# Routed expert tiles: the bias products of a pair of tiles stand in front of both tiles' weight products

### Which function is being tuned?

```python
flat = x.reshape(-1, 128)                      # 2048 tokens, in groups of 32 with one expert each
h = relu(flat @ Wi.T + bi)                     # HID = 256
for l in range(2):
    shared = h @ Ws[l, 0].T + bs[l, 0]
    routed = h @ Wr[l, e].T + br[l, e]         # e: the expert of the token's group of 32
    h = relu(shared + routed + h)
out = h @ Wo.T + bo
x = x + out
```

### What does the change do?

The bias matmul, with its wait on the bank, becomes a function of its own. For each layer it is now issued for both tiles of the pair, and then the weight products of both tiles are issued. The matmuls, their number and their operands are the same.

```diff
+            def bias(t, l):
+
+                i, b = t % CT, 3 + t % 2 * 2
+                use(b, "htt")
+                mm(bank[b][:, 0:HID], ohx[:, t // CT % 2, i * P:(i + 1) * P], bparts[:, l, :], start=True, stop=False,
+                   skip_group_check=True)
+
             def layer(t, l):
 
-                i, r, b = t % CT, t % 2, 3 + t % 2 * 2
-                o = bank[b][:, 0:HID]
-                use(b, "htt")
-                mm(o, ohx[:, t // CT % 2, i * P:(i + 1) * P], bparts[:, l, :], start=True, stop=False, skip_group_check=True)
+                r, b = t % 2, 3 + t % 2 * 2
                 ready(b - 1)
                 if l == 0 and t < 2:
                     pe.wait_ge(s_pair, 16 * 2 * GT)
@@
                 for l in range(L):
                     for t in pair:
+                        bias(t, l)
+                    for t in pair:
                         layer(t, l)
```

### Where does the old version spend its time?

How to read it: one execution, slowest core, us unless ns; L and a number is a source line. 1 busy time by engine, 2 the same in 40 slices (tenths; PEclk the granted TensorE clock), 3 DMA queues, 4 the chain that set the end, 5 groups by cost and what they waited for, 6 DMA issues and landing times.

```text
span 640.1 us, 13281 instructions
## 1 busy us (share of the span) xinstructions
PE 545.5 (85%) x5082; PEld 427.7 (67%) x5082; DVE 515.6 (81%) x907; ACT 372.2 (58%) x756; POOL 175.9 (27%) x186
## 2 busy tenths in 40 slices
PE   1876984999999999799998897999996756999985
PEld 1675972878775877766685575588786555566753
DVE  6799969997787857699949738899999898999420
ACT  1796893768885777685756836633421301565473
POOL 3301000075211100993522010121314000365741
PEclk9987995989998899998998999899999878899999
DMA  6484860022165156999599224020102844475750
GB/s 142 85 161 76 215 153 2 17 83 68 33 199 198 38 195 215 186 211 237 119 209 110 67 69 131 2 67 1 66 1 80 303 134 139 120 208 175 202 165 16
DMA packets 48857, 78.36 MB, mean 122 GB/s; under 512 B 5406, under 2 KB 24870, under 8 KB 48794
## 3 DMA queue, kind: packets, MB, share of 16 engines
q1 hardware_dynamic: 30714, 52.02, 26.0%
q0 software_dynamic: 15488, 22.02, 20.1%
q10 hardware_dynamic: 2592, 3.48, 2.0%
HBM read 80.61 MB, written 22.06 MB: 160 GB/s over the span
## 4 chain that ended last, share of the span: by engine, by line
PE 52%; DVE 26%; ACT 14%; issue 5%; DMA 1%; ACTq 1%; POOL 0%; SPq 0%; DVEq 0%
DVE arena L1633 15%; PE bank L698 11%; PE bank L710 11%; PE bank L627 10%; PE bank L863 5%; ACT arena L1137 5%; PE bank L824 2%; ACT maskT L1006 2%; PE bank L658 2%; PE bank L900 2%; ACT ysb L1089 1%; PE bank L808 1%; PE bank L576 1%; PE bank L603 1%; DVE arena L1489 1%
## 5 line engine op out<-in xcount | busy, mean ns | idle before, releaser
L483 POOL TENSOR_TENSOR x<-x,ysb 128x512 f32<-128x512 f32 x36 | 74.7, 2076 | 249.8 <-ACT ysb L1089 237.7
L1137 ACT ACTIVATE arena<-heads,nd 128x512 bf16<-128x512 f32 x176 | 112.0, 723 | 22.9 <-PE bank L627 22.3
L698 PE MATMUL bank<-hTc,arena 128*128 128x512 f32 x192 | 92.9, 638 | 5.6 <-ACT reg_c L1078 5.6
L1633 DVE SCALAR_TENSOR_TENSOR arena<-reg_b,nd,arena 128x1536 f32<-128x1536 f32 x48 | 92.0, 1979 | 0.0
L710 PEld LDWEIGHTS bank<-arena,reg_c 128*128 128x128 f32 x768 | 87.6, 192 | 4.8 <-issue 4.7
L710 PE MATMUL bank<-arena,reg_c 128*128 128x128 f32 x768 | 88.5, 275 | 0.0
L627 PEld LDWEIGHTS bank<-reg_b,arena 128*128 128x128 bf16 x1536 | 73.7, 99 | 7.1 <-DVE arena L1489 4.0
L1078 ACT ACTIVATE reg_c<-bank,b 128x512 f32<-128x512 f32 x96 | 65.0, 686 | 22.8 <-PE bank L698 22.6
L627 PE MATMUL bank<-reg_b,arena 128*128 128x99 bf16 x1536 | 74.9, 211 | 3.7 <-DVE arena L1489 3.7
L1089 ACT ACTIVATE ysb<-bank,comb 128x128 f32<-128x128 f32 x128 | 36.5, 367 | 65.0 <-PE bank L909 39.9
L1475 DVE TENSOR_TENSOR arena<-maskT,arena 128x2048 bf16<-128x2048 bf16 x36 | 50.4, 1401 | 27.4 <-ACT arena L1137 27.4
(11 more groups left out here) (195 smaller groups left out, 846.6 us busy)
## 6 DMA issues: line engine op xcount, KB each, us to landing
maskT<-routed_sums SPq DMA_DIRECT2D x48, 256.0 KB, 3.2
reg_c<-in_adj POOLq DMA_DIRECT2D x16, 512.0 KB, 7.9
arena<-in_w1T SPq DMA_DIRECT2D x16, 512.0 KB, 4.0
arena<-in_w2T SPq DMA_DIRECT2D x16, 512.0 KB, 4.9
routed_sums<-in_wsT SPq DMA_DIRECT2D x32, 256.0 KB, 5.6
routed_sums<-in_wrT POOLq DMA_DIRECT2D x32, 256.0 KB, 13.9
arena<-routed_sums SPq DMA_DIRECT2D x32, 256.0 KB, 3.0
routed_sums<-ident POOLq DMA_DIRECT2D x4, 1024.0 KB, 12.6
```

The costliest lines, as they stand in the source:

```text
L483: nc.gpsimd.tensor_tensor(xi, xi, ysb[:, e % 3, :].rearrange("p (t d) -> p t d", d=P), ALU.add).then_inc(s_acc, 1)
L698: mm(bank[b][:, :], w1[:, s, e % 2, c * P:(c + 1) * P], hTc[:, :], start=True, stop=True).then_inc(full[b], 1)
L1137: last = af(ind[:, q, b, j, :], sbc[:, h, :], ACT.Relu, bias=nd[:, q * QT + j, h:h + 1], scale=BIG)
L1633: last = v.scalar_tensor_tensor(p, row, nd[:, t, h:h + 1], p if h else maskT[:, t, columns], ALU.max, ALU.mult)
```

### What were the times without the change?

| what | value |
|---|---|
| time, median of 3 runs | 640.91 us (637.63 to 641.12) |
| time of the profiled execution | 641.88 us |
| its span | 640.1 us |
| mean granted TensorE clock | 0.942 |
| TensorE matmul (PE) busy | 545.5 us, 85% |
| TensorE weight load (PEld) busy | 427.7 us, 67% |
| VectorE (DVE) busy | 515.6 us, 81% |
| ScalarE (ACT) busy | 372.2 us, 58% |
| GpSimd (POOL) busy | 175.9 us, 27% |

### What was expected?

The prediction took alternating TensorE and ScalarE waits to bound the last 95 us. First layer 1.7 us plus second layer 0 to 0.8 us, less some loss to ScalarE, gave 2.0 us: 638.9 us, range 636.8 to 641.3.

### Did it help?

Change in run time: -0.41%.

| what | before | after |
|---|---|---|
| median of 20 runs each | 641.51 us (636.98 to 643.79) | 638.25 us (633.54 to 639.36) |
| ratio of the times | | 0.9959, 95% interval 0.9939 to 0.9978 |
| span of the profiled execution | 640.1 us | 636.5 us |
| mean granted TensorE clock | 0.942 | 0.942 |

What follows compares the result with a forecast made beforehand.

Steps and rivals of the forecast that it cites:

- The bias between the weight products costs 0.21 us of the chain.: Last 95 us: a bias product between the two tiles' weight products is on the chain and costs it 0.21 us.
- First layer: the second bias just fits into the wait for ScalarE.: TensorE's gap of about 0.2 us before the first weight product holds the second bias; 1.7 us saved over 8 times.
- Second layer: the second bias in front costs 0.11 us, and the later first tile is hidden.: Second bias delays the first weight product; evacuation hides under the second tile's products; 0 to 0.8 us saved in all.
- ScalarE, busy copying weights, takes some of it back.: Where ScalarE sets the pace, some of the 1.7 to 2.5 us is lost, so 2.0 us was taken.
- The sum.: Both layers' savings together: 1.7 to 2.5 us, taken as 2.0 us, for a time of 638.9 us.
- The forecast of a slower kernel: Second layer's delayed first tile delays its transpose 0.2 us in each of 8 pairs, first layer's gap full: about 642.5 us.

### Why was the prediction right, and the term in it that was too small?

The main cause of the measured gain: a bias product between the two tiles' weight products cost 0.36 us each time, and in front of them it costs nothing in the first layer and nothing or 0.10 us in the second. In the profiled executions the routed stage, the last 90 us or so, went from 88.74 us to 84.59 us. The time went from 641.51 us to 638.25 us, with a ratio of 0.9959 (0.9939 to 0.9978).

- **"The bias between the weight products costs 0.21 us of the chain."** This is the term that was mis-sized: it is 0.36 us (2.33 us for the two tiles' weight products before, 1.97 us after). The prediction took the chain's own entry for the bias and left out what it does to its neighbours: one tile's products take 1.09 us, but two tiles' in one run take 1.97 us and not twice 1.09. A bias matmul has the full 128x128 shape, the weight products the shape 128x32. A matmul of the full shape with only 8 columns, put back between the two tiles, made the second tile's products start 1.14 us after the first's; the same matmul in the shape 128x32 made it 0.92 us; none at all 0.88 us. So 0.22 us is the shape alone, and the wait shows as a later start, which no row books as a cost: the weight load of the full-shape matmul began only 1.02 us after the first tile's products, that of the 128x32 one 0.68 us after them. The page "TensorEngine Tiling (Array Packing)" of the Trainium skill, section "Tiling Modes", says that a change of the tiling mode drains TensorE, whereas going from one tile to another in the same mode does not; the two added matmuls agree, with 0.22 us between them. They differ in the size of the weight load as well (128 columns against 32), and no run here changed the one without the other.
- **"First layer: the second bias just fits into the wait for ScalarE."** Right from the second pair on: in the seventh, from the first bias to the first weight product it was 0.43 us before and 0.43 us after. In the first pair, at a granted clock of 0.50 (1.2 GHz), the weight products came 0.21 us later after the first hidden product than before. With the new order in the first layer alone, three pairs took 25.74 us instead of 26.88 us, 0.38 us a pair, where 0.21 us was forecast.
- **"Second layer: the second bias in front costs 0.11 us, and the later first tile is hidden."** Right in size where no attention products stand in front of the bias: the weight products start 0.31 us after the first bias instead of 0.20 us. In three of the pairs with attention products the second bias fits here too, into a wait for ScalarE (0.41 us before, 0.42 us after in the second pair). With the new order in the second layer alone, three pairs took 26.09 us, 0.26 us a pair (0.36 less 0.10), where 0 to 0.1 us was forecast, again for the term above.
- **"ScalarE, busy copying weights, takes some of it back."** Hardly. In the sixth and seventh pair ScalarE copies weights until after the first tile's products of the second layer have ended, and the transposes now wait 0.15 and 0.16 us for its evacuation. But the second tile's transpose had to wait for ScalarE before as well, and from the end of the weight products to the next pair's hidden products the seventh pair took 2.06 us instead of 2.00 us. The main loss was elsewhere. In the sixth pair TensorE waited 0.99 us for GpSimd's copy of the weights. Two additions on GpSimd that stand ahead of that copy took 9.09 us, until 0.7 us after VectorE's last attention product; in all six profiled executions with the additions in this place they ended that way, however early they began. Before the change that copy ended at 602.93 us and was used at 605.52 us, 2.6 us later; the faster TensorE used up that margin. With the copy moved ahead of them the stage took 83.63 us instead of 84.59 us; the same edit in the kernel before changed nothing (88.76 against 88.74 us). The page "SBUF — State Buffer" of the Trainium skill, section "SBUF: two separate sides", describes an exclusive lock on a port pair shared by GpSimd and VectorE, taken also by a VectorE operation with two SBUF inputs; the additions that end with VectorE's products agree, but no run here took the products away. Earlier in the same stage two such additions took only 1.91 us (from 566.49 us) beside VectorE products of the same line, so the lock by itself does not foretell the 9.09 us; what makes the difference stays open.
- **The sum.** Forecast 1.7 to 2.5 us, taken as 2.0. An estimate from the measured terms: 8 x 0.38 for the first layers, 5 x 0.26 and 3 x 0.36 for the second ones, less 0.2 for the first pair and 1.0 for GpSimd's copy, which is about 4.2 us, and the stage shows 4.15 us. The interval of the times, 1.4 to 3.9 us, lies around the forecast: that 2.0 us came close to the measured 2.6 us is partly luck. The gain of the stage was twice the forecast, and what stands ahead of the stage hid a part of it.
- **The forecast of a slower kernel**, in which the delayed first tile holds up its transpose in each pair and the gap of the first layer turns out full, did not happen: the transpose did wait 0.15 us, but the second layer alone made the stretch shorter, not longer.

Why the times show less than the 4.15 us of the stage is told in part by the times themselves. The 20 times before lie in two groups, 7 from 636.98 to 638.91 us and 13 from 640.91 to 643.79 us. After the change 1 lies at 633.54 us and 19 from 636.77 to 639.36 us. Lower group against lower, and upper against upper, the medians differ by 4.0 us both times (637.51 against 633.54, 642.33 against 638.30), as the stage does. Over all runs they differ by less, as the lower group held 7 runs of 20 before and 1 of 20 after. These groups were made after the fact, and one of them holds a single run.

The profiled executions show such a difference ahead of the stage. Two of the eight began the stage at 539.52 and 540.22 us, the others between 543.66 and 545.37 us. From 120 to 240 us the granted clock was 1.00 (2.4 GHz) in the two and 0.96 in the six, which in parts of it were at the lower level (1.2 GHz): from 222 to 230 us it was 0.79 to 0.86 in the six and 1.00 in the two, with TensorE busy for the whole 8 us in all of them. What stays open is why the clock went one way or the other on the same program of TensorE.

### What carries over to other kernels?

Keep matmuls of one array shape together: between small column tiles a single full-shape matmul costs its own columns and also the overlap of its neighbours, so price such a move by start to start of the work around it, not by the chain's entry for the moved instruction. Put short independent work where TensorE waits for an evacuation anyway. When one engine gets faster, look for what runs by another engine's clock: here a copy on GpSimd with 2.6 us in hand became a wait of 0.99 us. Where the times of one program fall into groups, compare group with group before the medians are compared.

### What did the runs show of the hardware?

- A matmul of 8 columns between runs of 128x32 matmuls moves the next run by 0.26 us in the shape 128x128 and by 0.04 us in the shape 128x32. With 256 columns (bf16) and the full shape it was 0.36 us.
- Two consecutive 128x256 bf16 matmuls of the full shape took 0.31 us to the start of the following 128x32 work, one took 0.20 us (granted clock 1.00): the second costs 0.1 us, half of what the first one does.
- Two GpSimd additions of 128x128 f32 took 0.92 us in the kernel before at 604.42 us. Beside the stream of VectorE's attention products, which have two inputs or more, they took 1.91 us in one place of the kernel after and 9.09 us in another; in that second place they took 6.50 to 9.09 us in six executions and ended 0.7 us after the last product each time. Four GpSimd copies of 128x512 f32 in the same place, in the kernel with the early copy, took 8.17 us, against 2.64 us later in the same execution, after that stream had ended:

```profile
592.00 8.17 POOL L531 COPY reg_c<-maskT 128x512 f32 x4 [8.43 <-PE bank L869]
...
605.79 2.64 POOL L531 COPY reg_c<-maskT 128x512 f32 x4 [1.06 <-PE bank L869]
```
